# Loading and preparing the x of the first steps from another queue and at other points of VectorE's program

### What does this kernel compute?

```python
def layernorm(x, eps=1e-05):
    m = jnp.mean(x, axis=-1, keepdims=True)
    v = jnp.var(x, axis=-1, keepdims=True)
    return (x - m) / jnp.sqrt(v + eps)

# x: 32 x 56 x 512, ctx_4096: 32 x 1500 x 512, all float32
Q = einsum('btx,dx->btd', layernorm(x), Wq) + bq
K = einsum('bpx,dx->bpd', ctx_4096, Wk) + bk
attn = softmax(einsum('btd,bpd->btp', Q, K) * 512 ** -0.5)
x = x + einsum('btp,bpd->btd', attn, ctx_4096)
x = x + einsum('bsi,io->bso', layernorm(x), sign) * softplus(scale)
```

### What does the change do?

- The x of step 1 is loaded by ScalarE's queue and that of step 2 too; before, both were loaded by SyncE's queue. The buffer is the same one, and the same wait stands ahead of each load.
- VectorE takes the statistics of x of step 1 and turns six pieces of the second third of the first keys ahead of the query bias, and adds the bias to the first queries in one go; before, it did the bias first, and the additions between the turns.
- The statistics of x of step 2 stand behind the splitting of the signs in step 0; its normalising, turning and column stand ahead of the first turn of step 1's keys, where they stood between these turns. The statistics of x of step 3 move behind the softmax bias of step 1.
- The first queries are spread by ScalarE by chunks, two copies for each piece of keys, and TensorE waits for two more copies at each piece where it waited for eight at every fourth.
- The softmax bias is computed by one operation instead of two.

```diff
...
         def x_of(p):
             return ([2], [3, 4], [5, 6])[p] if p < 3 else [p + 4] if p < STEPS - 4 else []
 
+        def load_x(queue, p, dst, loaded):
+            src = x_v[bass.ds(p, 1)].rearrange("n b t d -> (n b) t d")
+            for b in range(2):
+                queue.dma_start(dst[b * HALF:b * HALF + T, :], src[b]).then_inc(loaded, 16)
+
         @block.sync
         def _(sp):
             def load_keys(p, par, g, loaded=None):
...
                         src = ctx_rows[bass.ds(at, 128 * KPG), :].rearrange("(q k) d -> q (k d)", k=KPG)
                         sp.dma_start(dst, src).then_inc(loaded or keys_loaded[par], 16)
 
-            def load_x(p, dst, loaded):
-                src = x_v[bass.ds(p, 1)].rearrange("n b t d -> (n b) t d")
-                for b in range(2):
-                    sp.dma_start(dst[b * HALF:b * HALF + T, :], src[b]).then_inc(loaded, 16)
-
             def store(p):
                 dst = out_v[bass.ds(p, 1)].rearrange("n b t d -> (n b) t d")
                 for b in range(2):
...
                 sp.dma_start(wk[:, part, :], Wk.rearrange("(p c) x -> p c x", c=C)[:, part, :]).then_inc(w_loaded[i], 16)
                 sp.dma_start(wq[:, part, :], Wq.rearrange("(p c) x -> p c x", c=C)[:, part, :]).then_inc(w_loaded[i], 16)
             sp.wait_ge(x_zeroed, 2)
-            load_x(0, x_norm, x_norm_loaded)
+            load_x(sp, 0, x_norm, x_norm_loaded)
             for g in range(GROUPS):
                 load_keys(0, 0, g, loaded=first_loaded[g])
-            load_x(0, x_res, x_res_loaded)
+            load_x(sp, 0, x_res, x_res_loaded)
             for c in range(C):
                 sp.dma_start(signs[c][:, :], sign[c * 128:(c + 1) * 128, :]).then_inc(sign_loaded, 16)
-            sp.wait_ge(xn_ready, 1)
-            load_x(1, x_norm, x_norm_loaded)
             sp.wait_ge(setup_mm, C)
             sp.wait_ge(acc_k_ready, C)
             sp.wait_ge(acc_q_ready, C)
...
 
             def next_x(u):
                 sp.wait_ge(xn_ready, u)
-                load_x(u, x_norm, x_norm_loaded)
+                load_x(sp, u, x_norm, x_norm_loaded)
 
             def step(p, par, half):
                 if not is_first(p):
                     sp.wait_ge(x1_ready, p)
-                    load_x(p, x_res, x_res_loaded)
-                if p < 3:
+                    load_x(sp, p, x_res, x_res_loaded)
+                if p in (1, 2):
                     next_x(2 * p + 2)
                 if not is_first(p):
                     sp.wait_ge(result_ready, p)
...
 
             def first_q_spread(yc):
                 act.wait_ge(first_q_copied, yc + 1)
-                for s in (1, 3):
-                    for i in range(QUADS):
-                        f = (i + s) % QUADS
+
+                for f in range(QUADS):
+                    for s in (1, 3):
+                        i = (f - s) % QUADS
                         copy(qT[QUAD * i:QUAD * (i + 1), s - 1, yc, :, :],
                              queries_of[QUAD * f:QUAD * (f + 1), place(0), yc, :, :]).then_inc(first_q_spread_act, 1)
 
...
             nc.scalar.activation(glog[:], gexp[:], ACT.Ln, bias=1.0).then_inc(glog_ready, 1)
 
             nc.scalar.activation(unused[:], gabs[:], ACT.Exp, scale=-1.0)
+
+            act.wait_ge(xn_ready, 1)
+            load_x(act, 1, x_norm, x_norm_loaded)
             x_copy(0, bank_a)
             for xc in range(C):
                 act.wait_ge(setup_mm, xc + 1)
...
             def step(p, par, half):
                 if is_first(p):
                     x_copy(p + 1, bank_a)
+                    act.wait_ge(xn_ready, 2)
+                    load_x(act, 2, x_norm, x_norm_loaded)
                 else:
                     y_to_quadrants(p - 1)
                     y_high(p - 1)
...
                 nc.vector.reduce_max(smax[0:R, :], gmax[0:R, :], AX_X).then_inc(smax_ready, 1)
                 dve.wait_ge(smax_ready, p + 1)
                 dve.wait_ge(crow_ready, p + 1)
-                nc.vector.tensor_tensor(cmax[0:R, :], smax[0:R, :], crow[p % RING][0:R, :], ALU.add).then_inc(cmax_ready, 1)
-                dve.wait_ge(cmax_ready, p + 1)
-                nc.vector.tensor_tensor(ebias[0:R, :], crow[p % RING][0:R, :], cmax[0:R, :],
-                                        ALU.subtract).then_inc(ebias_ready, 1)
+
+                nc.vector.scalar_tensor_tensor(out=ebias[0:R, :], in0=smax[0:R, :], scalar=crow[p % RING][0:R, :],
+                                               in1=crow[p % RING][0:R, :], op0=ALU.add, op1=ALU.subtract,
+                                               reverse1=True).then_inc(ebias_ready, 1)
 
             def row_sums(p):
                 dve.wait_ge(exp_ready, (p + 1) * GROUPS)
...
             dve.wait_ge(first_loaded[0], 32)
             for j in range(SLOTS):
                 turn_thirds(0, 1, j, turned_parts)
+            x_stats(1)
+            dve.wait_ge(xstat_ready, 2)
+            x_aggregate(1)
+            dve.wait_ge(first_loaded[1], 32)
+            for j in range(EARLY):
+                turn_thirds(1, 1, j, turned_parts)
             dve.wait_ge(qbias_full, 1)
             nc.vector.tensor_scalar(qbias[:], bank_b[:, 16:16 + C], SCALE, None, ALU.mult).then_inc(qbias_ready, 1)
             nc.vector.tensor_scalar(cconst[:], bank_b[:, 16 + C:17 + C], SCALE, None, ALU.mult).then_inc(qbias_ready, 1)
...
             nc.vector.memset(
                 scores[:, QUADS - 1, 0:KT_N * QUAD].rearrange("p (k c) -> p k c", c=QUAD)[:, :, REST:QUAD],
                 LOW).then_inc(psum_set, 1)
-            dve.wait_ge(first_loaded[1], 32)
-            for j in range(EARLY):
-                turn_thirds(1, 1, j, turned_parts)
-                if j % 2 == 1:
-                    first_q_add(j // 2)
+            for yc in range(C - 1):
+                first_q_add(yc)
             dve.wait_ge(first_loaded[2], 32)
             for j in range(EARLY):
                 turn_thirds(2, 1, j, turned_ready)
                 if j == 1:
-                    for yc in range(EARLY // 2, C):
-                        first_q_add(yc)
+                    first_q_add(C - 1)
             for j in range(EARLY, SLOTS):
                 turn_thirds(1, 2, j, turned_ready)
-            x_stats(1)
-            dve.wait_ge(xstat_ready, 2)
-            turn(0, 0, 0, SLOTS)
-            x_aggregate(1)
-            for j in range(SLOTS + 1, J):
+            for j in range(SLOTS, J):
                 turn(0, 0, 0, j)
             dve.wait_ge(crep_ready, 1)
             c_column(0)
...
                     x1_centre(p - 1)
                     x1_turn(p - 1)
                     turns(p, par, half, range(AHEAD + 1, J - 1))
-                    if ahead:
+                    if ahead and p > 1:
                         x_stats(ahead[0])
                         dve.wait_ge(xstat_ready, ahead[0] + 1)
                     turns(p, par, half, (J - 1,))
-                    if ahead:
+                    if ahead and p > 1:
                         x_aggregate(ahead[0])
                     y_low(p - 1)
                 softmax_bias(p, par)
-                if ahead and not first:
+                if p == 1:
+                    x_stats(3)
+                    dve.wait_ge(xstat_ready, 4)
+                    x_aggregate(3)
+                elif ahead and not first:
                     x_normalise(ahead[0])
                     if len(ahead) == 1:
                         x_turn(ahead[0])
...
                     for c in range(C):
                         nc.vector.tensor_tensor(signs_low[:, c, :], signs[c][:, :], signs_high[:, c, :].bitcast(F32),
                                                 ALU.subtract).then_inc(signs_split, 1)
+                    x_stats(2)
+                    dve.wait_ge(xstat_ready, 3)
+                    x_aggregate(2)
                 nxt = (p + 1, 1 - par, half + par)
                 if p < 2:
                     q_add(q_count(p), bank_c, p + 1, 1, 0, C)
+                    if p == 1:
+                        x_normalise(3)
                 elif p == 2:
                     q_add(q_count(p) - 1, bank_c, 3, 2, 0, C // 2)
                     q_add(q_count(p), bank_b, 3, 2, C // 2, C)
...
                     finish(p - 1, 1 - par)
                 row_sums(p)
                 if first:
-                    turns(*nxt, (0, 1, 2, 3))
-                elif not last:
+                    x_normalise(2)
+                    x_turn(2)
+                    c_column(2, p)
+                    turns(*nxt, (0, 1))
+                if not last:
                     turns(*nxt, (2, 3))
-                x_late = 2 if first else ahead[1] if len(ahead) > 1 else None
-                if x_late:
-                    x_stats(x_late)
-                    dve.wait_ge(xstat_ready, x_late + 1)
+                if len(ahead) > 1:
+                    x_stats(ahead[1])
+                    dve.wait_ge(xstat_ready, ahead[1] + 1)
                 if not last:
```

(16 more changed lines are left out.)

### What does the profiler show before the change?

One profiled execution on the slowest core, in us unless ns is written; L12 is line 12 of the kernel. 1 busy time (PEld: TensorE's weight loads), 2 busy tenths in 40 slices (PEclk: granted clock), 3 DMA queues, 4 the chain that ended last, 5 costly groups with the idle time before them and its releaser, 6 DMA issues.

```text
span 494.2 us, 13365 instructions
## 1 busy us (share of the span) xinstructions
PE 484.1 (98%) x5690; PEld 275.4 (56%) x5690; DVE 387.6 (78%) x624; ACT 303.4 (61%) x796; POOL 32.1 (7%) x92
## 2 busy tenths in 40 slices
PE   7999999999999999999999999999999999999997
PEld 4565464574736556473645647474655647364545
DVE  2798989879888969888896978888797777778623
ACT  3295668556684966667595766668486626456420
POOL 1100010101001010000101000000100000000000
PEclk9999999999999999999999999999999999999999
DMA  8996855918567391937649193855819284680000
GB/s 280 419 378 277 326 234 188 383 45 336 213 246 324 131 417 61 377 155 295 273 154 409 53 411 131 319 230 202 367 53 423 94 341 190 255 294 20 21 19 19
DMA packets 22336, 115.65 MB, mean 234 GB/s; under 512 B 3481, under 2 KB 3705, under 8 KB 9993
## 3 DMA queue, kind: packets, MB, share of 16 engines
q1 hardware_dynamic: 21776, 114.75, 59.8%
q10 hardware_dynamic: 502, 0.06, 0.1%
HBM read 111.13 MB, written 3.67 MB: 232 GB/s over the span
## 4 chain that ended last, share of the span: by engine, by line
PE 81%; DMA 8%; DVE 6%; ACT 2%; SPq 1%; issue 1%; DVEq 0%
PE attended L847 31%; PE scores L872 28%; PE bank_c L811 8%; DMA keys<-in_ctx 5%; DVE turned L505 3%; PE scores L832 2%; PE bank_a L882 2%; PE bank_a L881 2%; PE bank_a L885 2%; PE scores L902 2%; DMA x_norm<-in_x 2%; DMA keys<-in_L_xattn_Wq 2%; ACT probs L419 1%; DVE gmax L586 1%; PE bank_b L832 1%
## 5 line engine op out<-in xcount | busy, mean ns | idle before, releaser
L505 DVE STREAM_TRANSPOSE turned<-keys 128x768 f32<-128x768 f32 x244 | 219.4, 947 | 3.3 <-DMA keys<-in_ctx 2.3
L872 PE MATMUL scores<-turned,qT 32*56 32x384 f32 (+1 forms) x3072 | 171.0, 478 | 0.8 <-DVE turned L505 0.7
L847 PE MATMUL attended<-keys,probsT 125*56 125x512 f32 x768 | 168.2, 594 | 0.9 <-ACT probsT L378 0.9
L872 PE MATMUL scores<-turned,queries_of 32*56 32x384 f32 (+1 forms) x1024 | 162.2, 478 | 0.0
L378 ACT ACTIVATE probs<-probs 32x128 f32<-32x128 f32 (+1 forms) x240 | 72.1, 300 | 75.5 <-DVE probs L626 70.0
L872 PEld LDWEIGHTS scores<-turned,qT 32*56 32x56 f32 x3072 | 90.2, 124 | 50.3 <-issue 20.6
L847 PEld LDWEIGHTS attended<-keys,probsT 125*56 125x56 f32 x768 | 52.5, 130 | 104.4 <-issue 102.8
L378 ACT ACTIVATE qT<-queries_of 32x448 f32<-32x448 f32 (+2 forms) x182 | 95.6, 525 | 8.5 <-DVE queries_of L578 2.3
L872 PEld LDWEIGHTS scores<-turned,queries_of 32*56 32x56 f32 x1024 | 63.0, 124 | 26.3 <-issue 18.2
L419 ACT ACTIVATE probs<-scores,ebias 120x512 f32<-120x512 f32 x48 | 32.5, 685 | 52.1 <-DVE ebias L593 52.1
L378 ACT ACTIVATE xnT<-xn_turned 32x128 f32<-32x128 f32 (+1 forms) x192 | 56.4, 294 | 8.1 <-DVE xn_turned L548 3.6
(11 more groups left out here) (120 smaller groups left out, 339.7 us busy)
## 6 DMA issues: line engine op xcount, KB each, us to landing
keys<-in_ctx SPq DMA_DIRECT2D x95, 1024.0 KB, 8.6
x_norm<-in_x SPq DMA_DIRECT2D x32, 112.0 KB
x_res<-in_x SPq DMA_DIRECT2D x32, 112.0 KB
out<-x1n SPq DMA_DIRECT2D x30, 112.0 KB
keys<-in_ctx SPq DMA_DIRECT2D x1, 896.0 KB
keys<-in_L_xattn_Wk SPq DMA_DIRECT2D x1, 768.0 KB, 6.6
keys<-in_L_xattn_Wq SPq DMA_DIRECT2D x1, 768.0 KB, 8.5
probsT<-in_L_ffn_sign SPq DMA_DIRECT2D x2, 256.0 KB, 20.4
```

Of the source, the lines that this page charges most:

```text
L505: nc.vector.transpose(turned[:, j % SLOTS, :, :, :, :].rearrange("p g b k c -> p (g b k) c"), keys[par][:, :, :, :, QUAD * j:QUAD * (j + 1 ...
L847: mm = pe.matmul(attended[b * HALF:b * HALF + T, :], probsT[0:Q, k, b * HALF:b * HALF + T], keys[par][0:Q, g, b, k - KPG * g, :], start=(k ...
L872: mm = pe.matmul(columns[b * HALF:b * HALF + T, :, :, 0:n], q, turned[rows, j % SLOTS, :, b, :, 0:n], start=(j == 0), stop=(j == J - 1))
```

### How fast was the old version?

| what | before |
|---|---|
| device time, median of 3 (lowest to highest) | 495.1 us (494.76 to 496.19) |
| the profiled execution's own time, and its span in the trace | 495.8 us, 494.2 us |
| PE busy | 484.1 us (98%) |
| DVE busy | 387.6 us (78%) |
| ACT busy | 303.4 us (61%) |
| mean DMA rate | 234 GB/s |
| granted TensorE clock | 1.0 |

### What was predicted before the run?

TensorE was taken to bound the kernel. About 1 us won in step 0 plus 1.43 us of waiting filled in step 1, less 0.5 to 1 us for late x, gave about 1.9 us gain: 493.2 us, between 491.6 and 495.4.

### What happened to the run time?

Change in run time: +0.26%.

The kernel after takes 497.05 us (median of 14 runs, 495.85 to 498.12) against 495.99 us for the kernel before on the same chip (14 runs): a ratio of 1.0026, with a 95% interval from 1.0014 to 1.0039. It is slower by about 1.1 us; the forecast was 493.2 us. That forecast was counted from 495.1 us, the median of 3 runs; over 14 runs the kernel before takes 0.9 us more, so of the 3.9 us between forecast and result 0.9 us is the starting point.

The account below looks back on a forecast made before the run.

Parts of the forecast that it names:

- TensorE bounds the kernel, and only the first 70 us can be won or lost: Whole kernel: TensorE busy 484.1 of 494.2 us; savings possible only in the first 70 us, moving all later steps forward once.
- VectorE's idle 2.27 us ahead of the query bias is filled with turns and statistics, and the softmax and attention of step 0 come about 1 us sooner: Step 0: filling VectorE's idle time brings last turns and step 1's x 1 to 2 us sooner, attention matmuls about 1 us.
- What is taken out of VectorE's stretch of turns from 47.28 us (2.7 us) fits ahead of step 1's keys; x of step 2 landing late costs 0.5 to 1 us: Step 1: 2.7 us of work moves into 1.43 us of waiting plus about 1 us won; late x costs 0.5 to 1.
- If loads on ScalarE's queue land late, VectorE stands still at both places and the time is about 497.0 us: Strongest contrary case: late x loads stall VectorE before the query bias and step 1's turns, about 497.0 us; slower had chance 0.10.
- the last of three small loads on that queue: Set-up, sign for late loads: the small scale load issued near 1.7 us let VectorE start only at 8.49.

### Why was the prediction wrong?

The main cause of the slower time: the change makes VectorE wait for x of steps 1 and 2 at points that these loads do not reach in time, with work for TensorE queued behind each wait. Either wait alone costs what both cost. With only the wait for x of step 1 ahead of the query bias the kernel took 497.28 us (ratio to the kernel before 1.0031, 95% interval 1.0020 to 1.0043); with only x of step 2 prepared ahead of step 1's first turn it took 497.01 us (1.0022, 1.0010 to 1.0034); with both, as in the change, 497.05 us (1.0026, 1.0014 to 1.0039); with both undone, 495.44 us (0.9998, 0.9985 to 1.0012). They do not add up since the first hides the second: when the set-up is late, VectorE comes to x of step 2 only at 47.5 us and waits 0.34 us; when the set-up is in time, it waits 2.89 us. In the traces the three slower kernels meet only after step 1: attention of step 1 starts 0.72 us late with x of step 2 alone, against 1.88 us with x of step 1 alone and 1.77 us with both, but attention of step 4 starts at 166.95, 167.65 and 166.75 us, against 165.08 us before. Where the kernel with x of step 2 alone loses the further 1.15 us was not followed.

- *TensorE bounds the kernel, and only the first 70 us can be won or lost.* Right in the main: attention of step 1 already starts 1.77 us late, and the kernel ends 1.1 us late. But what stands at step 1 does not simply move all later steps, as the forecast had it: the lateness changes by up to about 1 us on the way to the end, and why was not followed.
- *VectorE's idle 2.27 us ahead of the query bias is filled with turns and statistics, and the softmax and attention of step 0 come about 1 us sooner.* This is the step that failed first. The statistics waited 4.16 us for x of step 1, the bias came 4.0 us later (26.70 us), TensorE stopped for 1.74 us, was granted half its clock for a while, and began the first scores 3.56 us later. The forecast put this wait at nothing. Without it, and with the six turns still ahead of the bias, the bias came at 23.11 us and TensorE went from its first queries to its first scores in 5.80 us, against 5.73 us before. So the turns ahead of the bias cost nothing, but the gain of 1 us was not there either: TensorE had not been waiting for the bias before, and VectorE's idle time ahead of it was not time that TensorE could win.
- *What is taken out of VectorE's stretch of turns from 47.28 us (2.7 us) fits ahead of step 1's keys; x of step 2 landing late costs 0.5 to 1 us.* The second failing term. Asked for at 39.84, 41.95 or 43.44 us, that x was read at 47.32, 47.56 and 47.86 us, no sooner than the last of step 1's keys, which in the two runs where VectorE waited for them were there at 47.28 and 47.24 us. So there was no room ahead of them, and with the set-up in time the first turn moved from 47.28 us to 51.01 us, 3.7 us instead of 0.5 to 1 us, and TensorE waited 1.27 us for a turned piece in the scores of step 1, against 0.70 us before. With x of step 2 loaded early into another buffer the first turn came at 48.05 us and the kernel took 494.37 us against 495.50 us, 1.1 us faster (ratio 0.9980, 0.9964 to 0.9996): the gain by moving the work exists, 1.1 of the 1.9 us forecast, and was given away by the load.
- *If loads on ScalarE's queue land late, VectorE stands still at both places and the time is about 497.0 us.* This is what happened in kind: the loads landed late and VectorE stood still. That its price agrees with the measured 497.05 us is luck: it stood for 1.9 us over the kernel before and for two full waits, and measured were 1.1 us and a second wait of only 0.34 us, from a starting point 0.9 us higher. The chances kept 0.10 for slower and 0.32 for a time within 0.3% of the kernel before, where the ratio of 1.0026 lies; the 0.58 for faster is what failed. The forecast leaned on the last of three small loads on that queue, read 6.8 us after it was asked for. The trace of the kernel before held a nearer row, the load of a later x over SyncE's queue beside keys:

```profile
84.55 0.86 SPq L271 DMA_DIRECT2D x_norm<-in_x  x2
...
95.23 0.69 DVE L526 BATCH_NORM_STATS2 xstat<-x_norm 120x6 f32<-120x512 f32 x1 [1.69 <-DMA x_norm<-in_x]
```

Asked for at 84.55 us, that x was read 10.7 us later, after a wait of 1.69 us; x of step 1 in the change took 8.1 us (15.77 to 23.91 us). The sum should have used such a row.

### What carries over to other kernels?

Before a wait on a load is moved ahead of other work of an in-order engine, read from the trace when that load lands at the traffic of that stretch, not when it can be issued; and look at what stands behind the wait. A load that has to be early needs a buffer that is free early: here one that was idle until that data's own next use turned a loss of 0.2% into a gain of 0.2%. And undo both halves of a change, singly and together: here each half alone cost the whole, and a test that undid only one would have cleared it wrongly.

### What did the runs show of the hardware that was not expected?

A load of 224 KB took 4.4 to 8.1 us on ScalarE's queue, from asking to reading, while keys streamed on SyncE's queue. Asked for at 15.77 us, x of step 1 was read at 23.91 us. In the run with its wait taken away the second third of the first keys was there at 21.11 us and the last third only at 27.06 us, though all of them are asked for before 7 us: the x came between keys that had been asked for long before it, so it neither passed them all nor waited for them all. x of step 2, asked for at three times 3.6 us apart, was read within 0.54 us (47.32 to 47.86 us), just as the DMA traffic ended (a DMA share of 0.67 from 44 to 46 us, and of 0.12 from 46 to 48 us in the kernel after). That the traffic is the reason is argued from these landings; no run took the keys away. Nor does a run read the same x as early from SyncE's queue, so whether the choice of queue matters is not shown. The Trainium skill, page "DMA: Bandwidth & Descriptors", section "Issuing engines are not separate DMA queues", says that DMAs run on the same 16 DMA engines and interleave whichever engine started them; the x of step 1 that landed between the thirds of the keys agrees with that.

A stop of TensorE of 1.74 us was followed by a granted clock of 0.50 (1.2 GHz) from 28.4 to 30.4 us, so that three short groups took 1.8 us more than before (5.22 us against 3.38 us, the sums of the three durations). With matmuls of no use in the place of the stop the clock stayed at 1.00 and the three took 3.53 us. In the run with the moves in the steps undone, where TensorE stopped for 1.69 us, the clock fell to 0.58 and 0.50 in the stretches from 28.4 to 32 us.

In one profiled execution TensorE paused 1.7 us in the first scores, released by nothing that the profile shows; in the next execution of the same kernel it did not. What that was stays open.
